# One wait dropped, biases in three buffers and a wider bias product in the 128-row expert tiles of a decoder layer

**Profiler page.** One profiled execution on the slowest core, in us unless ns is written; L12 is line 12 of the kernel. 1 busy time (PEld: TensorE's weight loads), 2 busy tenths in 40 slices (PEclk: granted clock), 3 DMA queues, 4 the chain that ended last, 5 costly groups with the idle time before them and its releaser, 6 DMA issues. The chain is left out here.

```text
span 1213.1 us, 21281 instructions
## 1 busy us (share of the span) xinstructions
PE 1087.2 (90%) x7718; PEld 906.2 (75%) x7718; DVE 837.9 (69%) x1517; ACT 585.7 (48%) x1000; POOL 628.3 (52%) x526
## 2 busy tenths in 40 slices
PE   4999699999999989998999999915999999999887
PEld 2655457777777777686777888815999999998665
DVE  4699447778648877558785444444889878888774
ACT  1254423545515445423554544405666766666553
POOL 6249207667537684567584233223355655555342
PEclk9999899999999999999999999966999999999999
DMA  8533301111120111201111211029456766566670
GB/s 190 151 125 123 101 21 46 48 31 39 36 67 17 44 26 48 53 13 31 38 38 39 48 48 40 19 79 307 182 214 231 265 218 233 220 254 234 239 256 10
DMA packets 94020, 134.09 MB, mean 111 GB/s; under 512 B 40929, under 2 KB 75444, under 8 KB 88029
## 3 DMA queue, kind: packets, MB, share of 16 engines
q1 hardware_dynamic: 78813, 111.68, 28.0%
q0 software_dynamic: 15104, 21.06, 6.3%
HBM read 111.50 MB, written 23.91 MB: 112 GB/s over the span
## 5 line engine op out<-in xcount | busy, mean ns | idle before, releaser
L1797 DVE TENSOR_TENSOR wlow<-wraw,whigh 128x2048 fp32r<-128x2048 f32 x69 | 158.2, 2292 | 6.6 <-ACT whigh L1895 6.6
L2009 PE MATMUL psH<-xhigh,whigh 128*128 128x256 f32 x512 | 145.7, 285 | 3.0 <-DVE wlow L1797 1.5
L2009 PE MATMUL psH<-xlow,whigh 128*128 128x256 f32 x512 | 143.9, 281 | 0.0
L2009 PE MATMUL psH<-xhigh,wlow 128*128 128x256 f32 x512 | 143.9, 281 | 0.0
L1895 ACT ACTIVATE whigh<-wraw 128x2048 fp32r<-128x2048 f32 x69 | 132.3, 1918 | 21.7 <-DMA wraw<-in_L_ffn_w 21.7
L1392 PEld LDWEIGHTS psD<-vo,pT 128*128 128x128 f32 x1024 | 123.9, 192 | 23.8 <-issue 20.1
L1392 PE MATMUL psD<-vo,pT 128*128 128x128 f32 x1024 | 134.1, 278 | 6.6 <-issue 4.9
L1675 POOL TENSOR_TENSOR idle<-e_less 128x1 f32<-128x1 f32 x42 | 49.6, 1181 | 169.0 <-DMA ids_now<-ids 90.2
L746 ACT ACTIVATE pT<-psA 77x512 f32<-77x512 f32 x128 | 76.0, 593 | 71.4 <-PE psA L1374 68.9
L702 ACT ACTIVATE o2T<-psA 128x512 f32<-128x512 f32 x64 | 38.2, 597 | 141.7 <-PE psA L1402 141.2
L474 POOL TENSOR_TENSOR ve<-mv,eps 128x2 f32<-128x2 f32 x32 | 6.2, 195 | 188.3 <-DVE mv L986 120.2
(11 more groups left out here) (268 smaller groups left out, 2870.8 us busy)
## 6 DMA issues: line engine op xcount, KB each, us to landing
wraw<-in_L_ffn_w SPq DMA_DIRECT2D x69, 1024.0 KB, 7.6
tokens<-out_rows POOLq DMA_DIRECT2D x32, 256.0 KB, 6.4
kT<-k_cols SPq DMA_DIRECT2D x16, 308.0 KB, 2.8
vo<-v_rows SPq DMA_DIRECT2D x16, 308.0 KB
xb<-in_x SPq DMA_DIRECT2D x32, 128.0 KB
b2s<-in_L_ffn_b SPq DMA_DIRECT2D x23, 128.0 KB
k_cols<-qT SPq DMA_DIRECT2D x4, 616.0 KB
v_rows<-pT SPq DMA_DIRECT2D x4, 616.0 KB
```

Of the source, the lines that this page charges most:

```text
L1797: tt(wlow[k][:, i, :], wraw[k][:, i, :], whigh[par][:, i, :].bitcast(F32), ALU.subtract)\
L2009: ins = mm(psH[:, q % 2 * PAIR + c, part, :], lhs, rhs, start=i == 0, stop=i == len(passes) - 1)
```

**Starting point.**

| | before |
|---|---|
| median of 3 runs, us | 1220.26 (1219.96 to 1222.94) |
| the profiled execution's own time, us | 1214.85 |
| its span, us | 1213.1 |
| mean granted TensorE clock | 0.979 of full speed |
| PE (TensorE) busy | 1087.2 us, 90% |
| DVE (VectorE) busy | 837.9 us, 69% |
| ACT (ScalarE) busy | 585.7 us, 48% |
| POOL (GpSimd) busy | 628.3 us, 52% |
| in 840 to 1112 us (256-row tiles): PE, DVE, DMA share | 270.41 of 272 us, 231.27 us, 0.63 |
| in 1138 to 1151 us (128-row tiles): PE, DVE, DMA share | 11.59 of 13 us, 8.71 us, 0.73 |

**Computes.**

```python
logits = jnp.einsum('bsd,de->bse', x, router_w) + router_b
top1 = jnp.argmax(jax.nn.softmax(logits, axis=-1), axis=-1)
out = jnp.zeros_like(x)                       # x: 16 x 256 tokens of 256
for i in range(8):
    h = jnp.einsum('bsd,df->bsf', x, w1[i]) + b1[i]     # 256 -> 2 x 1024
    a, g = jnp.split(h, 2, axis=-1)
    y = jnp.einsum('bsh,hd->bsd', a * jax.nn.sigmoid(g), w2[i]) + b2[i]   # 1024 -> 256
    out = out + jnp.where((top1 == i)[..., None], y, 0.0)
```

**Modification.** TensorE's wait for `g_split`, the count of finished low parts of the gated values, before a hidden product is kept only for a 256-row tile that follows a 128-row one, which this order of tiles never has. The bias tiles `b1s`, `b1r` and `b2s` get three buffers in place of two, and the load for tile t + 3 is issued where that for t + 2 was. The bias product contracts over all 128 partitions in place of 3; GpSimd clears `b1r` once, ahead of its first gathers, and SyncE waits for that before the first bias load.

```diff
+    BDEPTH = 3
...
-        b1s = sb("b1s", [P, 2, 2 * HC])
-        b1r = sb("b1r", [P, 2, 2 * HID], BF16)
-        b2s = sb("b2s", [P, 2, C])
+        b1s = sb("b1s", [P, BDEPTH, 2 * HC])
+        b1r = sb("b1r", [P, BDEPTH, 2 * HID], BF16)
+        b2s = sb("b2s", [P, BDEPTH, C])
...
-            return 32 * (t // 2 + 1)
+            return 32 * (t // BDEPTH + 1)
...
             def load_bias(t, e):
-                par = t % 2
+                par = t % BDEPTH
...
+            third = expert(2)
+            sp.wait_ge(rows_cleared, 1)
             load_bias(0, first)
             load_bias(1, second)
+            load_bias(2, third)
...
                 sp.wait_ge(y_done, t + 2)
-                if exists(t + 2):
-                    load_bias(t + 2, e)
+                if exists(t + 3):
+                    load_bias(t + 3, later)
...
+            nc.gpsimd.memset(b1r[:], 0.0).then_inc(rows_cleared, 1)
             pool.wait_ge(tokens_stored[0], 32 * (B // 2 + 1))
...
                     if not IS_BIG[t]:
-                        pe.wait_ge(bias_in[par], biases(t))
+                        pe.wait_ge(bias_in[t % BDEPTH], biases(t))
                 pe.wait_ge(h_done, item + 1)
-                if item >= 2 and not IS_BIG[(item - 2) // PAIRS_HID]:
+                if IS_BIG[t] and item >= 2 and not IS_BIG[(item - 2) // PAIRS_HID]:
                     pe.wait_ge(g_split, item - 1)
...
-                    passes = [(ones[0:B1_PIECES, :], both(b1r[0:B1_PIECES, par, :]))]
+                    passes = [(ones[:], both(b1r[:, t % BDEPTH, :]))]
```

More of the change, by code:

```diff
@@ L1546, in experts @@
         w_split = [sem(f"w_split{i}") for i in range(PIECES)]
-        bias_in = [sem("bias_in0"), sem("bias_in1")]
+        bias_in = [sem(f"bias_in{k}") for k in range(BDEPTH)]
+        rows_cleared = sem("rows_cleared")
         ids_in = [sem(f"ids_in{i}") for i in range(DEPTH)]
@@ L1644, in _ @@
                 load_piece(1, second, i)
-            third = expert(2)
             for i in range(KC):
@@ L1690, in bias_x2 @@
                 pool.wait_ge(xs_in[slot], gathered(t))
-                pool.wait_ge(bias_in[slot % 2], biases(t))
+                pool.wait_ge(bias_in[t % BDEPTH], biases(t))
                 k = halves(t)
                 nc.gpsimd.tensor_tensor(xs[:, slot, 0:k, C:2 * C], xs[:, slot, 0:k, C:2 * C],
-                                        b2s[:, slot % 2:slot % 2 + 1, :].to_broadcast([P, k, C]), ALU.add)\
+                                        b2s[:, t % BDEPTH:t % BDEPTH + 1, :].to_broadcast([P, k, C]), ALU.add)\
                     .then_inc(x2_biased, 1)
@@ L1907, in sigmoids @@
                     if q == 0:
-                        act.wait_ge(bias_in[t % 2], biases(t))
+                        act.wait_ge(bias_in[t % BDEPTH], biases(t))
                     for c in range(PAIR):
@@ L1911, in sigmoids @@
                         ins = nc.scalar.activation(sig[:, q % 2, c, :], psH[:, q % 2 * PAIR + c, 1, :], ACT.Sigmoid,
-                                                   bias=b1s[:, t % 2, k:k + 1])
+                                                   bias=b1s[:, t % BDEPTH, k:k + 1])
                 else:
```

**Forecast.** It took TensorE (2.76 us a phase) and VectorE (2.8 us) as nearly balanced bounds of the 128-row tiles, so 2.9 us instead of 3.53: 27 steps of 0.63 us, 17 us gained, 1203.5 us, range 1197 to 1211.

**After the run.** Run time stayed within half a per cent, up by 0.30%.

| | before | after |
|---|---|---|
| median of 20 runs, us | 1220.11 (1216.20 to 1224.78) | 1223.49 (1221.75 to 1225.83) |
| ratio to before, 95% interval | | 1.0030 (1.0021 to 1.0039) |
| the profiled execution, us (span) | 1214.85 (1213.1) | 1222.31 (1220.6) |
| start: VectorE's copy in the table building to the first transposes, us | 25.48 | 30.73 |
| 256-row tiles: first to sixteenth finish (`ys<-psY`), us | 255.02 | 262.51 |

The three stretches are differences of start times in the timelines. They make +5.25, +7.49 and -7.29 us. The profiled execution of before was quicker than any of its 20 timed runs, so the spans lie 7.5 us apart and the medians only 3.4; about 1.7 us of the spans' difference is already there at 805 us, in code that the change does not touch.

The account below looks back on a forecast made before the run.

Parts of the forecast that it names:

- The 256-row tiles should not move.: Tiles of 256 rows, ahead of the last seven expert tiles: no change in their time forecast.
- The clearing of the bias rows: On GpSimd: could hold up the first gathers, faster phases then only waiting for weights, about 1226 us; slower given chance 0.03.
- VectorE is the next limit: 128-row tiles: VectorE needs 11.1 us a tile or 2.8 us a phase; 2.9 us taken, 17 us gained.
- The dropped wait overlaps the phases: 128-row tiles: next hidden product overlaps gating and low part of the phase before; 0.43 us a phase saved on TensorE.
- the third buffer removes the wait for bias rows: 128-row tiles: three bias buffers have the rows landed two tiles early, so TensorE's 6.3 us of waits go.
- The wide bias product saves half of 0.24 us: 128-row tiles: 128-partition product probably loses the 0.24 us after it, counted by half; TensorE alone then about 2.76 us a phase.

**Why the prediction was wrong.**

It forecast 1203.5 us, 17 us faster; measured was 1223.49, 3.4 us slower than 1220.11. By the profiles the miss has three parts: the 128-row tiles gained 7.3 us and not 17, the 256-row tiles lost 7.5 us, and the start lost 5.3 us. The main cause of a loss in place of a gain: the three bias buffers pushed the activation tiles behind them by 5,184 bytes, from 64 bytes past a multiple of 128 onto a multiple, and TensorE's 256-column matmuls then came more slowly in the 256-row tiles, 838 instead of 864 in 100 us at the same granted clock. That stage took 262.5 us instead of 255.0. With 64 unused bytes put in front of those tiles the changed kernel took 1215.9 us, 0.9958 of the kernel before (0.9945 to 0.9971), so the placement alone turned a gain of 0.4% into a loss of 0.3%. The kernel before with the same 64 bytes took 1227.4 us, 1.0056 (1.0040 to 1.0073).

- **"The 256-row tiles should not move."** This step failed: they lost 7.5 us, through addresses, with no instruction, wait or transfer of theirs on a longer path. The prediction put this term at nothing without a reason, while the larger bias buffers moved what lies behind them.
- **The clearing of the bias rows was named only as a way to a slower kernel, at about 1226 us, through held-up gathers and phases that wait for weights.** The forecast itself put it at nothing; it cost 5.3 us at the start. The gathers were late, but not behind the clearing on GpSimd: the clearing held a small copy of VectorE, in the chain of table building that everything behind waits for: 6.00 us instead of 0.17. With the clearing moved behind that chain the copy took 0.17 us, the start was 4.8 us shorter and the kernel took 1220.3 us. The Trainium skill, "SBUF — State Buffer", section "Who interferes with whom", states that a VectorE copy in a two-port mode and a GpSimd instruction lock each other out for whole instructions, and that the one issued first goes first. The trace agrees with the lock in that the copy ends 0.03 us after the clearing, but not with the order, for which the measured rows decide: the copy's row begins 0.74 us before the clearing's, while GpSimd still issued a transfer. Before the change the same copy began as far into such an issue (0.23 us) and took 0.17 us. No row shows the copy's mode. Phases did wait for weights (ScalarE 11.3 us, and not at all once the loads no longer waited for the stores), and this way to a slower kernel held nothing of the 7.5 us in the 256-row tiles; that its 1226 us lies near the measured time is luck.
- **"VectorE is the next limit", 2.9 us a phase, 17 us gained.** This step failed in the size: the 128-row stage gained 7.3 us. VectorE's durations were as forecast, but a loop that the prediction did not read came before VectorE's 11.1 us a tile: finish, store, token numbers, gather, bias addition and next finish, 14.3 us in the tile shown, since the load of token numbers waits for the store four tiles back and GpSimd handles gather and bias addition in order. Before the change that loop already ended only 1.1 us ahead of the finish (bias addition done at 1156.92, finish at 1158.03). With token numbers in eight buffers, so that the load no longer waits for the store, the period fell to 11.2 us, the stage to 75.9 us from 86.5, and the kernel took 1208.3 us, 0.9902 of before (0.9886 to 0.9919). That stage was then 17.9 us shorter than before the change (93.8), about the 17 us that were forecast. Whether VectorE sets the 11.2 us stays open: it was busy for 10.4 us a tile there, TensorE for 10.6, and the DMA share was 0.88. Some 4 us of that run's gain lie in the 256-row tiles, whose activations were 32 bytes off a multiple of 128 in it; no run tried that shift alone.
- **The dropped wait overlaps the phases, the third buffer removes the wait for bias rows.** Both held. The dropped wait alone made the kernel 0.9962 of before (0.9948 to 0.9976), with the wait for the rows grown from 6.3 to 11.4 us; with three buffers that wait is gone from the trace.
- **The wide bias product saves half of 0.24 us.** This term was undersized: it saved all of it, 2.55 us a phase in a tile with its weights there, against 2.83 us with the product over 3 partitions. TensorE alone needs 2.55 us, not 2.76.

In the profiles the parts make +7.5 us (placement), +5.3 us (clearing) and -7.3 us (128-row tiles). The medians show 3.4 us rather than their sum of 5.5. Each stretch is read from one profile, and the 128-row stretch alone read 86.5, 88.7 and 87.1 us in the changed kernel, with its clearing moved, and with the 64 bytes, though its instructions are the same in all three.

**What to carry to other kernels.**

Before forecasting a gain from a dropped wait, follow each buffer of the stage around its whole loop, through the engines and transfers that look idle: here the store of one tile came back through token numbers, gather and bias addition with 1.1 us to spare. A buffer that grows moves every tile allocated behind it; where TensorE is busy without a gap, compare matmuls per 100 us between the two traces, and try a pad, before looking for a cause in the schedule. Work handed to an idle GpSimd was not free here: beside its clearing of 5.2 us a copy of VectorE took 6.00 us in place of 0.17; placed where VectorE's chain had ended, the clearing held up no instruction of VectorE.

**What the runs showed of the hardware that was not expected.**

The rate of back-to-back matmuls of 256 float32r columns depended here on where the operands lie, at a granted clock of 1.00 (the 2.4 GHz level) throughout. With weights on multiples of 128 bytes, activations 64 bytes off ran 864 to 867 matmuls in 100 us, 32 bytes off 853, and on a multiple 838 or 839 (three kernels at 64 bytes, one at 32, four on a multiple). The Trainium skill, "SBUF — State Buffer", section "Who interferes with whom", says that TensorE never waits on anyone. As far as the other engines go, the trace agrees: with the change, between 880 and 1080 us, the mean spacing is 0.120 us where VectorE idles and where it works, and the same for ScalarE and for GpSimd. So TensorE is slower on a multiple while they idle, too. Whether its weight loads and its matmuls' own reads meet each other was not tried.

A product over 3 partitions between products over 128 cost 0.28 us more than the same product over 128 (2.83 against 2.55 us a phase; 2.82 to 2.86 us in the changed kernel with the product over 3 put back). Whether that comes from the partitions alone or from the change of weights around it was not separated.
